# Unread products around the first maxima, and interleaved rows of queries and keys, in an attention and expert kernel

## The diff under test

The rows of QS and KS change places: term t of channel d stood in partition 16 t + d and stands in 6 d + t. Each transfer now fills every sixth partition, and the queries, before in three transfers of 48, 32 and 16 rows, come in six of 16 rows. The number of awaited increments follows (9 transfers of 16 before, 12 after). TensorE computes products into PS bank 3 that nobody reads: 14 ahead of the first piece of the maxima, and one ahead of each of the other 19 pieces of the first four pairs.

```diff
-SPLITS = ((0, 3, 0), (48, 2, 1), (80, 1, 2))
+TERMS = ((0, 0), (1, 0), (2, 0), (0, 1), (1, 1), (0, 2))
...
-                    for p0, n, _ in SPLITS:
-                        e.dma_start(QS[r][p0:p0 + HD * n, :, :],
-                                    SC[0, b, half, 0:n].rearrange("q d h t -> (q d) (h t)")).then_inc(ld_in[r], 16)
+                    for t, (q, _) in enumerate(TERMS):
+                        e.dma_start(QS[r][t:96:6, :, :], SC[0, b, half, q].rearrange("d h t -> d (h t)")).then_inc(ld_in[r], 16)
                     w = rank["qk", b, 2 + half] - 1
                     e.wait_ge(sc_out[w % 2], 48 * (w // 2 + 1))
-                    for p0, n, part in SPLITS:
-                        for p in range(p0, p0 + HD * n, HD):
-                            e.dma_start(KS[r][p:p + HD, :, :],
-                                        SC[1, b, half, part].rearrange("d h t -> d (h t)")).then_inc(ld_in[r], 16)
+                    for t, (_, k) in enumerate(TERMS):
+                        e.dma_start(KS[r][t:96:6, :, :], SC[1, b, half, k].rearrange("d h t -> d (h t)")).then_inc(ld_in[r], 16)
...
                 elif kind == "max":
                     i, n = a
+                    if (i, n) == (0, 0):
+                        keep_busy(14)
+                    elif i < LAG:
+                        keep_busy(1)
                     g, r = i // 4, (i // 4) % RG
...
-                    e.wait_ge(ld_in[r], 144 * (g // RG + 1))
+                    e.wait_ge(ld_in[r], 192 * (g // RG + 1))
```

## The computation

```python
qkv = (x @ w_qkv).reshape(b, s, 3, HEADS, HEAD_DIM)
q, k, v = qkv[:, :, 0] / scale, qkv[:, :, 1], qkv[:, :, 2]
scores = jnp.einsum('bqhd,bkhd->bhqk', q, k)
scores = jnp.where(causal_mask[None, None], scores, NEG)
attn = jax.nn.softmax(scores, axis=-1)
out = jnp.einsum('bhqk,bkhd->bqhd', attn, v).reshape(b, s, HIDDEN) @ w_out
x = _layernorm(x + out)
# experts: softmax router, top 4 of 32, weights of the four normalised to sum 1
gate_up = jnp.einsum('TD,EDF->TEF', x, gate_up_proj)
g, u = jnp.split(gate_up, 2, axis=-1)
next_states = jnp.einsum('TEF,EFD->TED', u * silu(g), down_proj)
x = _layernorm(x + (next_states * router_weights[..., None]).sum(axis=1))
```

## The kernel as it stood

| what | before |
|---|---|
| time, median of 3 runs | 454.87 us |
| profiled execution: time, span | 454.2 us, 452.3 us |
| mean granted clock of TensorE | 0.96 |
| PE busy | 394.0 us, 87% |
| PEld busy | 239.9 us, 53% |
| DVE busy | 294.1 us, 65% |
| ACT busy | 238.9 us, 53% |
| POOL busy | 236.7 us, 52% |
| q1 (loads and stores by hardware queue) | 54.83 MB, 48.9% of 16 engines' span |
| on the chain that ended last: PE, DVE, DMA | 57%, 16%, 7% |
| KS<-scratch_qk | 48 transfers of 128 KB, 7.6 us to landing |
| QS<-scratch_qk | 24 transfers, on the page 8 of them of 384 KB, 5.2 us to landing |

### Its profile

One profiled execution on the slowest core, in us unless ns is written; L12 is line 12 of the kernel. 1 busy time (PEld: TensorE's weight loads), 2 busy tenths in 40 slices (PEclk: granted clock), 3 DMA queues, 4 the chain that ended last, 5 costly groups with the idle time before them and its releaser, 6 DMA issues.

```text
span 452.3 us, 10512 instructions
## 1 busy us (share of the span) xinstructions
PE 394.0 (87%) x3012; PEld 239.9 (53%) x3012; DVE 294.1 (65%) x891; ACT 238.9 (53%) x522; POOL 236.7 (52%) x373
## 2 busy tenths in 40 slices
PE   5837599999998888997799899899899999989891
PEld 3513356555465434653446346666577677756460
DVE  1215475488655998589988957886366666645584
ACT  2511135577555557555685654666366566655242
POOL 4402113343323237762488177477777776655772
PEclk9987569999999999999999999999899999999997
DMA  5769519256666734849682945364665556437693
GB/s 167 157 133 162 169 32 153 75 139 143 115 147 187 151 68 95 211 132 203 151 256 74 266 117 166 105 181 150 195 187 165 166 161 179 141 79 257 270 397 123
DMA packets 52982, 72.68 MB, mean 161 GB/s; under 512 B 9778, under 2 KB 45244, under 8 KB 51392
## 3 DMA queue, kind: packets, MB, share of 16 engines
q1 hardware_dynamic: 45744, 54.83, 48.9%
q0 software_dynamic: 6912, 16.93, 10.3%
q10 hardware_dynamic: 272, 0.26, 0.2%
HBM read 44.24 MB, written 29.66 MB: 163 GB/s over the span
## 4 chain that ended last, share of the span: by engine, by line
PE 57%; DVE 16%; DMA 7%; issue 7%; POOL 6%; SPq 3%; ACT 2%; ACTq 0%; DVEq 0%; POOLq 0%
PE PS L656 10%; PE PS L798 6%; PE PS L678 6%; PE PS L755 6%; DVE MX L1352 5%; DMA scratch_qk<-PA 5%; POOL scratch_slots L1691 4%; PE PS L777 4%; PE PS L624 4%; PE PS L730 4%; PE PS L742 2%; PE PS L759 2%; PE PS L937 2%; PE PS L827 2%; DVE MX L1354 2%
## 5 line engine op out<-in xcount | busy, mean ns | idle before, releaser
L1068 ACT ACTIVATE PT<-PS 128x512 f32<-128x512 f32 x160 | 93.0, 596 | 53.3 <-PE PS L777 48.3
L1352 DVE TENSOR_REDUCE MX<-PS 128x1 f32<-128x384 f32 (+1 forms) x192 | 88.6, 502 | 31.7 <-PE PS L759 31.4
L1700 POOL DMA_INDIRECT scratch_y<-Y,XG x80 | 79.7, 997 | 34.3 <-issue 18.0
L1672 POOL TENSOR_SCALAR_AFFINE_SELECT PT<-PT 128x256 f32<-128x256 f32 (+1 forms) x140 | 50.7, 370 | 85.5 <-ACT PT L1068 83.4
L755 PE MATMUL PS<-KS,QS 96*128 96x512 bf16 (+3 forms) x256 | 64.9, 317 | 26.7 <-DVE MX L1352 12.6
L1691 POOL DMA_INDIRECT scratch_slots<-XP,RI x64 | 64.4, 1006 | 38.1 <-DVE XP L1286 18.5
L656 PE MATMUL PS<-W,XGT 128*64 x320 | 61.5, 336 | 1.2 <-DVE WG L1207 0.8
L777 PE MATMUL PS<-QS,KS 98*128 98x512 bf16 (+3 forms) x256 | 61.4, 301 | 1.2 <-ACT PT L1068 1.1
L658 PE MATMUL PS<-WG,XGT 128*64 128x192 f32 x320 | 61.6, 336 | 0.0
L755 PEld LDWEIGHTS PS<-KS,QS 96*128 96x128 bf16 x256 | 22.0, 102 | 58.6 <-DVE MX L1352 28.7
L656 PEld LDWEIGHTS PS<-W,XGT 128*64 128x64 f32 x320 | 41.0, 138 | 13.4 <-issue 8.8
(11 more groups left out here) (233 smaller groups left out, 675.1 us busy)
## 6 DMA issues: line engine op xcount, KB each, us to landing
XG<-scratch_slots SPq DMA_DIRECT2D x160, 65.0 KB
scratch_qk<-PA SPq DMA_DIRECT2D x48, 128.0 KB
KS<-scratch_qk SPq DMA_DIRECT2D x48, 128.0 KB, 7.6
W<-_L_ffn_gate_up_proj_dram SPq DMA_DIRECT2D x16, 288.0 KB, 3.8
YL<-scratch_y SPq DMA_DIRECT2D x8, 512.0 KB, 6.6
QS<-scratch_qk SPq DMA_DIRECT2D x8, 384.0 KB, 5.2
W<-in_L_ffn_down_proj_dram SPq DMA_DIRECT2D x8, 288.0 KB, 5.0
scratch_slots<-pad SPq DMA_DIRECT2D x17, 130.0 KB, 8.3
```

Source lines behind the costliest of these rows:

```text
L1068: e.activation(PT[:, p % NPT, n, :], PS[:, 2 + (rank[u] - 1) % 2, :], ACT.Exp).then_inc(st_exp, 1)
L1352: t = e.tensor_reduce(M[:, h, qt:qt + 1], PS[:, kk, c0:c0 + w], AX.X, ALU.max)
L1700: e.indirect_dma_start(out=YK[:, :], out_offset=bass.IndirectOffsetOnAxis(ap=XG[:, j % NXG, D + 1:D + 2].bitcast(I32), axis=0), in_=Y[:, j ...
```

## Timing with the edit

Run time went down by 1.3%.

| | before | after |
|---|---|---|
| time, median of 20 runs | 455.68 us | 452.33 us |
| ratio, 95% interval | | 0.9867 (0.9836 to 0.9897) |
| profiled execution: time, span | 454.2, 452.3 us | 452.55, 450.6 us |
| mean granted clock | 0.96 | 0.97 |
| PE busy | 394.0 us, 87% | 397.5 us, 88% |

The ratio leaves out runs that are over 1.5% above the fastest of the same kernel, 8 of the 20 after and 1 of the 20 before, which the medians hold: by the ratio the kernel is 455.68 x (1 - 0.9867) = 6.1 us faster, by the medians 3.4 us.

A forecast was written before the change was run, and what follows sets the result against it. It took the start to be bound by stores of query and key parts waiting behind QS and KS loads, not by an engine. 454.9 - 4.5 (loads) - 2 (clock) = 448.4; it predicted 448.5 us, range 443 to 455.

The forecast's parts named there:

- The step that stores behind the loads bind the start: At the start, stores of query and key parts queue behind QS and KS loads; two waits, 7.96 and 8.56 us.
- The step that neighbouring partitions make the loads slow: KS transfers into 16 neighbouring partitions cause the low 148 GB/s; rows six apart might raise the rate by half.
- The term for the waits: Quicker QS and KS loads take about 3 us off each of the two store waits, 6 us together.
- The term for issuing: Three more query transfers per load cost 1.4 us: hidden in a store wait first, on the path in the second load.
- The term for the clock: Unread products on TensorE partly keep up the clock, about half from 50 to 60 us; 2 us net gain.
- The step that the 14 products fill the wait for keys: Before the first maxima, fourteen products of about 0.22 us at full clock fill most of the 4.14 us wait.
- The step that later nothing more is won: After the start TensorE is the limit, so quicker loads bring nothing.
- The way to the other side, 459 us: Partitions don't matter, issuing costs 1.4 us, nine half-clock products add 3.9 us: about 459 us; no separate chance given.

## Looking back

### Why the prediction was right

The gain has two causes of about equal size. The new places of the rows alone gave a ratio of 0.9933 (0.9902 to 0.9963) and the unread products alone 0.9936 (0.9897 to 0.9975), about 3 us each; both together gave 0.9867 (0.9836 to 0.9897), 6.1 us, or 3.4 us by the medians of all runs. The prediction had 6.5 us: 4.5 for the rows and 2 for the products. That the two parts add up isn't shown: each interval is 1.4 us or more wide to either side, and at the first expert products the traces have 4.1 us for the rows, 3.9 for the products and 5.9 for both.

The traces show where each part works. I count from an early event that the change doesn't touch, ScalarE's third copy of the query and key parts. The rows bring the end of the second wait for stores forward, from 31.9 us to 27.8 alone. The products shorten what follows, up to the first transposed scores: 12.9 us before and also with the rows alone, 11.2 with the products alone, 10.9 with both.

**The step that stores behind the loads bind the start: right.** The two waits for the stores of the parts on the chain fell from 7.96 and 8.56 us to 3.28 and 3.75 us.

**The step that neighbouring partitions make the loads slow: right, and shown.** With twelve transfers into 16 neighbouring partitions a transfer of keys still took 7.0 us to land, and the 16 DMA engines were full (share 1.02) at 131 GB/s; with rows six apart it took 2.7 us, and with the rows two apart in 32 partitions 3.0 us (185 GB/s at a share of 0.68). Number and size of the transfers are the same in the three. The Trainium skill, page "SBUF — State Buffer", section "Door 1: The DMA port swizzle", says that four neighbouring partitions share a port of 16 and that a transfer's rate goes with the number of ports that its partitions reach. By its table 16 neighbours reach 4 ports and 32 partitions 8; the three landings and rates agree with that in their order. No run here counts ports.

**The term for the waits: too small.** It had 3 us off each; 4.7 and 4.8 came off, 9.5 in place of 6.

**The term for issuing: too small in both loads.** It had 1.4 us in all. It had the first load's hidden in a wait; but the stores behind that load were issued at 23.51 us in place of 21.65, 1.9 us later. For the second load it counted three transfers more at the old price, 1.4 us. But an issue with rows apart costs 0.59 us and among neighbours 0.42, so the keys' six became dearer as well: 3.75 us in place of 2.74. With the rows alone, 12.7 us lay between the two waits in place of 9.3. With all products it was 13.7 us, 4.4 more than before, one issue of 1.60 us among them. So 1.8 us ahead of the first wait (counted from the third copy of the parts) and 4.4 ahead of the second, 6.2 in all, went back in the whole change. The net is 3.2 us by the end of the second wait, and 4.1 with the rows alone, for a term of 4.5. That it came so near is luck: both sides of the sum were too small, by 3.5 and by 4.8 us.

**The term for the clock: right in size.** It had 2 us; the stretch behind the second store wait became 2.0 us shorter with the whole change and 1.7 with the products alone. Work at 50 to 60 us, where TensorE was busy 8.55 of 10 us at a granted clock of 0.50, now goes at 0.96: 16 small float32 products took 1.87 us in place of 3.46. It had nine single products there at half clock, 0.43 us each; six fall there, five of them at full clock.

**The step that the 14 products fill the wait for keys: wrong, without harm to the sum.** That wait, 4.14 us, was there only with the slow loads. With the rows apart and no products, TensorE started the maxima at once, 8.2 us after the third copy of the parts, and with the 14 in front 11.0 us after it. Nor is it the 14 that bring the gain in clock. With the rows apart and the 14 alone, the clock was 1.00 from 32 to 40 us, yet 0.50 from 50 to 60, and the stretch behind the store wait took 12.9 us as before. With the 19 single ones alone it took 10.2 us, at a clock of 1.00 from 46 to 60 us, and the time was 0.9831 (0.9739 to 0.9923) of before. The 14 also go with a longer last issue of keys, 1.60 us in the whole change and 1.57 with the 14 alone, where it is 0.59 without them, right on the path to the second store wait; what makes it longer the traces don't show.

The Trainium skill has this clock in "TensorE: Matmul & The Clock Gate", section "What's actually happening". The rows agree with its two levels, 1.2 and 2.4 GHz, as 0.50 and 1.00: an unread product takes 0.43 us at 0.50 and 0.22 at 1.00.

**The step that later nothing more is won: right.** The changed kernel was 5.2 us ahead at the first transposed scores and 5.9 us at the first expert products, 216 us later. In this pair of traces most of that is lost again at the end (the spans differ by 1.7 us), at a low clock near 420 us, which stays open.

**The way to the other side, 459 us, needed slow loads in spite of the step and products at half clock.** Neither came about. With twelve transfers into neighbours the loads stayed slow, and that alone took 1.0151 (1.0099 to 1.0204) of the time before, about 7 us more, where that way charged 1.4 us for the issues; 2.7 us of it arise by the end of the second store wait, and the rest wasn't followed.

Open is whether the single products without the 14 are better than the whole change. In the trace they led by 2.4 us at the experts: 1.5 us from the earlier end of the second store wait, about 1 of it that issue, and most of the rest from the stretch behind it, where TensorE idled 2.62 us in place of 6.36 and held the clock. The times don't separate the two kernels.

### What to carry to other kernels

When DMA engines are full and still move little, look at which partitions each transfer fills: here spreading 16 rows over 32 partitions was nearly enough, and it made each issue dearer, so count the issues of the queue if they lie on the chain. Unread products paid here where TensorE itself set the pace shortly afterwards, not where it waited for stores anyway; a clock saved early was lost again in the next long wait. When a change has two parts, ask whether one removes the wait that the other is meant to fill. Test the parts each alone, for two errors of a sum can cancel.

### What the runs showed of the hardware that was not expected

- An issue on SyncE's queue takes 0.42 us with 16 neighbouring partitions and 0.59 us with 16 partitions two or six apart, for the same 128 KB.
- Rows two apart in 32 partitions land in 3.0 us, six apart in 96 in 2.7 us, neighbours in 7.0 us: three times the width again brings little.
- A kernel that loses the clock sooner can keep it later: with the clock at 0.62 from 32 to 40 us TensorE waited 2.62 us in the next gap and held 1.00; with 1.00 in that stretch it waited 6.36 us and fell to 0.50. Part of the shorter gap is that the store wait itself ended 1.5 us sooner there.
- With 14 unread products ahead of the first maxima one later issue on SyncE's queue took 1.60 us (1.57 with the 14 alone) in place of 0.59. The cause isn't shown.
